# Matmuls that nobody reads in PE's waits of the five stages behind the attention block, and a key-norm floor with one input operand

**Trace summary.** The page is one execution under the profiler, slowest core; times in us unless marked ns, Lnnn a source line. Parts: engine busy times, 40 slices in busy tenths (PEclk is TensorE's granted clock), DMA queues, the critical chain, the costliest instruction groups (busy, mean ns, idle before and its releaser), DMA issues. The chain is left out here.

```text
span 1091.9 us, 20193 instructions
## 1 busy us (share of the span) xinstructions
PE 942.1 (86%) x6604; PEld 690.3 (63%) x6604; DVE 683.5 (63%) x2624; ACT 590.4 (54%) x1606; POOL 316.7 (29%) x461
## 2 busy tenths in 40 slices
PE   3999997868788888899999999997999953874898
PEld 2777774545555656677777777774777742473558
DVE  2556556676667676565666655653856577886631
ACT  2777775556667666666666666552333312552321
POOL 0333335655444552123233323334000000000090
PEclk9999998889999998999999999997999986897699
DMA  8300000000000000000000500002000040000000
GB/s 281 114 2 2 1 2 1 1 20 1 2 1 1 1 2 1 1 2 2 2 2 18 233 2 2 2 2 58 2 1 1 1 174 0 1 1 23 1 1 20
DMA packets 15548, 26.71 MB, mean 24 GB/s; under 512 B 2347, under 2 KB 12630, under 8 KB 14678
## 3 DMA queue, kind: packets, MB, share of 16 engines
q1 hardware_dynamic: 14934, 23.85, 6.2%
q0 software_dynamic: 512, 1.58, 0.7%
HBM read 24.90 MB, written 0.52 MB: 23 GB/s over the span
## 5 line engine op out<-in xcount | busy, mean ns | idle before, releaser
L309 POOL TENSOR_SCALAR arena<-arena,recip 128x256 f32<-128x256 f32 (+3 forms) x384 | 200.6, 536 | 438.0 <-DVE recip L272 437.9
L244 ACT ACTIVATE arena<-arena,negmax 128x256 f32<-128x256 f32 (+3 forms) x384 | 208.5, 544 | 74.0 <-DVE negmax L289 73.2
L201 PE MATMUL ps<-ident,arena 128*128 128x128 f32 x960 | 152.8, 281 | 15.5 <-DVE arena L264 12.1
L201 PEld LDWEIGHTS ps<-ident,arena 128*128 128x128 f32 x960 | 113.5, 143 | 67.3 <-issue 55.4
L289 DVE CUSTOM_DVE_ANT_0 arena<-ps,kmask_all 128x512 f32<-128x512 f32 x128 | 87.9, 691 | 92.5 <-PE ps L189 91.2
L189 PE MATMUL ps<-arena 64*128 64x256 f32 (+2 forms) x768 | 99.4, 378 | 4.3 <-DVE negmax L289 3.6
L213 PE MATMUL ps<-arena 128*64 128x128 f32 (+1 forms) x1280 | 98.6, 292 | 0.0
L213 PEld LDWEIGHTS ps<-arena 128*64 128x64 f32 x1280 | 70.5, 137 | 31.7 <-issue 25.9
L289 DVE CUSTOM_DVE_ANT_0 arena<-ps,mask 128x256 f32<-128x256 f32 x128 | 48.7, 422 | 66.2 <-PE ps L189 44.7
L264 DVE COPY arena<-ps 128x512 f32<-128x512 f32 (+1 forms) x128 | 83.4, 652 | 3.1 <-PE ps L201 3.0
L1376 ACT ACTIVATE arena<-ps 128x512 f32<-128x512 f32 x72 | 42.9, 597 | 71.0 <-PE ps L1335 71.0
(11 more groups left out here) (317 smaller groups left out, 1814.9 us busy)
## 6 DMA issues: line engine op xcount, KB each, us to landing
experts<-in_fc SPq DMA_DIRECT2D x1, 2304.0 KB, 10.4
experts<-in_proj SPq DMA_DIRECT2D x1, 2304.0 KB, 14.0
experts<-in_inter SPq DMA_DIRECT2D x1, 2048.0 KB, 10.2
experts<-in_output SPq DMA_DIRECT2D x1, 2048.0 KB, 15.6
arena<-in_L_ffn_wqkv SPq DMA_DIRECT2D x2, 768.0 KB
rows<-in_rows SPq DMA_DIRECT2D x1, 1090.0 KB, 6.7
arena<-in_L_xattn_Wkv SPq DMA_DIRECT2D x1, 1024.0 KB, 7.9
arena<-in_L_ffn_w SPq DMA_DIRECT2D x2, 341.0 KB
```

The source lines that it names most:

```text
L201: last = nc.tensor.transpose(net.ps[:, self.turn_bank + u % 2, dst:dst + P], net.probs[:, u % 4, src:src + P], net.ident[:])
L244: nc.scalar.activation(x, x, ACT.Exp, bias=net.negmax[:, u % 4, i:i + 1], scale=-1.0, accum_out=net.sums[:, u % 4, i:i + 1]).then_inc(self ...
L309: nc.gpsimd.tensor_scalar(x, x, net.recip[:, u % 4, i:i + 1], 1.0, ALU.mult, ALU.mult).then_inc(self.normed, 1)
```

**Old kernel.**

- time, median of 3 (lowest to highest): 1095.25 us (1094.72 to 1098.78)
- profiled execution: its time, its span: 1093.7 us, 1091.9 us
- mean granted clock of PE: 0.939
- busy: PE, DVE, ACT, POOL: 942.1, 683.5, 590.4, 316.7 us

**Task.**

```python
x = x + L0_xattn(layernorm(x), ctx);  x = x + L0_ffn(layernorm(x))      # L0_ffn: 2 layers of local attention + MLP
x = x + L1_xattn(ctx, layernorm(x));  x = x + L1_ffn(layernorm(x))      # 8 experts, top 2, and a shared one
x = x + L2_xattn(layernorm(x), ctx);  x = x + L2_ffn(layernorm(x))      # window of 3 rows; 4 experts, top 2
x = x + L3_xattn(layernorm(x), ctx);  x = x + L3_ffn(layernorm(x))      # causal; 8 experts, top 1, capacity 128
# inside the local attention of L0_ffn:
def l2norm(t):
    return t / jnp.clip(jnp.linalg.norm(t, axis=-1, keepdims=True), 1e-12)
```

**Change tried.** A helper issues n matmuls of the identity with a 128 x 256 table into a PSUM bank that nobody reads. They are put at the head of each of the five stages, ahead of and behind waits for the variance (`var_ready`), into two waits of layer 2's attention, ahead of layer 2's expert jobs and at the end of that stage. In the local attention the floor becomes a maximum over two neighbouring values, the sum and a constant 1e-24 written once, and the factor 2^30 moves into the scale of ScalarE's Ln and the Newton step's constant.

```diff
-        def seed(cols, var_ready, i, seed_ready):
+        def seed(cols, var_ready, i, seed_ready, scale=1.0):
...
-            link(nc.scalar.activation(net.lnv[:, cols], net.veps[:, cols], ACT.Ln))
+            link(nc.scalar.activation(net.lnv[:, cols], net.veps[:, cols], ACT.Ln, scale=scale))
...
-            link(nc.vector.scalar_tensor_tensor(t, y, -0.5 * factor, y, ALU.mult, ALU.mult))
+            link(nc.vector.scalar_tensor_tensor(t, y, -0.5 * factor ** 3, y, ALU.mult, ALU.mult))
...
-            nc.vector.scalar_tensor_tensor(net.veps[:, self.front_cols], net.ssq[:, 0:NT, :].rearrange("p t h -> p (t h)"), 1e-24,
-                                           net.unit[:], ALU.max, ALU.mult).then_inc(self.front_var, 1)
+            nc.vector.reduce_max(net.veps[:, self.front_cols], net.ssq[:].rearrange("p t h k -> p (t h) k"), AX.X).then_inc(self.front_var, 1)
...
+def keep_busy(nc, net, bank, n):
+    for _ in range(n):
+        nc.tensor.matmul(net.ps[:, bank, 0:S], net.ident[:], net.iota[:], start=True, stop=True)
... layer 1's experts
             pe.wait_ge(net.w1f_loaded, net.w1f_count)
+            keep_busy(nc, net, 4, 4)
+            pe.wait_ge(var_ready, 1)
+            keep_busy(nc, net, 4, 3)
             pe_turn_half(pe, 0)
... layer 2's attention
+            keep_busy(nc, net, IDLE, 3)
+            pe.wait_ge(var_ready, 1)
+            keep_busy(nc, net, IDLE, 3)
...
+            for t in range(1, T):
+                pe.wait_ge(dots_done, t + 1)
+                keep_busy(nc, net, IDLE, 2)
...
                     last.then_inc(mix_turned, 1)
+                    if t < T - 2:
+                        keep_busy(nc, net, IDLE, 2)
... layer 2's experts
+            keep_busy(nc, net, 0, 6)
+            pe.wait_ge(var_ready, 1)
+            keep_busy(nc, net, 0, 6)
             pe.wait_ge(rows_ready, 1)
...
             pe.wait_ge(hid_copied, T)
+            keep_busy(nc, net, 7, 2)
...
+            keep_busy(nc, net, 7, 13)
... layer 3's attention
+            keep_busy(nc, net, 0, 3)
+            pe.wait_ge(var_ready, 1)
+            keep_busy(nc, net, 0, 4)
... layer 3's experts
             pe.wait_ge(w_res, 32)
+            keep_busy(nc, net, 7, 3)
+            pe.wait_ge(var_ready, 1)
+            keep_busy(nc, net, 7, 7)
+            pe.wait_ge(var_ready, 2)
+            keep_busy(nc, net, 7, 4)
...
+                    if n == 1:
+                        pe.wait_ge(var_ready, 4)
+                        keep_busy(nc, net, 7, 3)
                     pe.wait_ge(rows_ready, n + 1)
```

More of the change, by code:

```diff
@@ L730, in between @@
                                (-4, 0, lambda i: rows(i, 0)), (-4, 2, lambda i: rows(i, 1)), (8, 2, copy_h), (9, 0, gate),
-                               (-3, 2, lambda i: seed(self.front_cols, self.front_var, i, self.front_seed)), (-2, 2, copy_v),
+                               (-3, 2, lambda i: seed(self.front_cols, self.front_var, i, self.front_seed, 2.0 ** 30)), (-2, 2, copy_v),
                                (-2, 2, lambda i: copy_q(i, 0)), (-1, 0, lambda i: copy_q(i, 1))))
@@ L794, in sum_squares @@
             dve.wait_ge(self.squares_ready, NT * i + t + 1)
-            nc.vector.reduce_sum(net.ssq[:, t, :], m["squares"][:, t, :].rearrange("p (h d) -> p h d", d=DH), AX.X).then_inc(self.summed, 1)
+            nc.vector.reduce_sum(net.ssq[:, t, :, 0], m["squares"][:, t, :].rearrange("p (h d) -> p h d", d=DH), AX.X).then_inc(self.summed, 1)
         def norms_in(i):
             dve.wait_ge(self.summed, NT * (i + 1))
-            nc.vector.scalar_tensor_tensor(net.veps[:, self.front_cols], net.ssq[:, 0:NT, :].rearrange("p t h -> p (t h)"), 1e-24,
-                                           net.unit[:], ALU.max, ALU.mult).then_inc(self.front_var, 1)
+            nc.vector.reduce_max(net.veps[:, self.front_cols], net.ssq[:].rearrange("p t h k -> p (t h) k"), AX.X).then_inc(self.front_var, 1)
         def norms_out(i):
@@ L1481, in _ @@
         def _(pe):
+            IDLE = 7
+            keep_busy(nc, net, IDLE, 3)
+            pe.wait_ge(var_ready, 1)
+            keep_busy(nc, net, IDLE, 3)
             for j in range(halves):
@@ L2131, in _ @@
             nc.vector.memset(net.ones[:], 1.0)
-            nc.vector.memset(net.unit[:], 2.0 ** 30)
+            nc.vector.memset(net.ssq[:, :, :, 1], 1e-24)
             nc.vector.memset(net.ones_b[:], 1.0)
@@ L2234, in program @@
         net.share, net.ident = sb("share", [P, 2]), sb("ident", [P, P])
-        net.unit = sb("unit", [P, 16 * NT])
         net.next_row, net.next_tile = sb("next_row", [P, P]), sb("next_tile", [P, P])
@@ L2246, in program @@
         net.negmax, net.sums, net.recip = (sb(n, [P, 4, 2]) for n in ("negmax", "sums", "recip"))
-        net.ssq, net.rnorm = sb("ssq", [P, LT, 16]), sb("rnorm", [P, LT, 16])
+        net.ssq, net.rnorm = sb("ssq", [P, NT, 16, 2]), sb("rnorm", [P, LT, 16])
         net.s6, net.vals, net.relation, net.comb = sb("s6", [P, T, 2, WIN]), sb("vals", [P, T, 5]), sb("relation", [P, T, 5]), sb("comb", [P, T, 8])
```

**Outcome.** Faster: a run takes 0.96% less time than it did.

The changed kernel takes 1085.04 us (median of four, 1083.12 to 1087.60) against 1095.72 us for the kernel before beside it: a ratio of 0.9904, 95% interval 0.9883 to 0.9925, or 10.5 us less by the ratio (10.7 between the medians). Its profiled execution has a span of 1082.6 us and a mean granted clock of 0.973 (0.939 before).

A forecast was written before the change was run, and what follows sets the result against it. Behind the attention block, PE's idle norm chains halve its clock, slowing the first matmuls on the path to the end. Full clock gives 11.0 us and the norm floor 1.5: 1083 us predicted, between 1078 and 1089.

The forecast's parts named there:

- 11.0 us of clock: Stages behind the attention block: added matmuls fill PE's waits, so the first real matmuls run at full clock; 11.0 us over five stages.
- the norm floor: Local attention's 32-column operation: 1.39 to about 0.2 us, eight times; little on the path since GpSimd's scaling waits anyway; 1.5 us.
- The first stage: Layer 1's experts: full clock saves about 2.3 us on eight matmuls and 1.4 on transposes and logits ahead; 3.7 us.
- Layer 2's attention: The first half's output products, 3.39 against 2.05 us, delay the second half's; full clock gives 1.7 us.
- a few tenths: Blocks of three to seven added matmuls fit between variance and first rows; no more than a few tenths of delay.
- Layer 3's attention: Full clock in this stage gives 1.0 us; no further detail stated.
- Layer 3's experts: Six matmuls at 7.67 us, mostly at a clock of 0.50, with transposes and logits: full clock gives 3.2 us.
- Layer 2's experts: Columns come sooner, but VectorE's second norm holds the statistics back, so full clock gives 1.4 us.
- eight times: The norm floor's operation of 32 columns was expected to shorten from 1.39 to about 0.2 us at eight occurrences.

**Why the prediction was right in total, and wrong stage by stage.**

The prediction was 1083 us, 12 us less, from 11.0 us of clock and 1.5 us of the norm floor. Measured were 1085.04 us, 10.5 us less. That the total came this close is in part luck: timed one by one, the added matmuls gave 6.1 us where 11.0 were forecast and the floor 2.8 where 1.5 were, and within the stages a term that was too small stood against three that were too large. The main cause of the gain is the one that it named: PE's granted clock in the stages behind the attention block. With the added matmuls alone the kernel took 1088.79 us (ratio 0.9944, about 6.1 us less). With each of them cut from 256 to 8 columns, and the new floor kept, it took 1092.51 us (0.9977), the same as with the floor alone, 1091.54 us (0.9974). Number, places and waits of the added instructions were the same, so only their columns, and with them the clock, can carry it. Over layer 1's first expert products the granted clock was 1.00 with full ones and 0.72 with thin ones (windows of the two kernels, the clock is the third number from the end):

```profile
746.00:754.00 8.00, 8.00 (x28) 4.18 (x28) 4.67 (x7) 4.47 (x8) 4.73 (x5) 1.00 0.65 158
```

```profile
748.00:758.00 10.00, 10.00 (x21) 4.95 (x22) 4.15 (x6) 4.07 (x7) 3.90 (x5) 0.72 0.44 111
```

**The first stage was sized right.** The prediction took 2.3 us for the eight first products of layer 1's experts and 1.4 for the transposes and logits ahead of them. The products went from 9.43 to 7.11 us, the head from 10.43 to 9.10 (from the stage's first matmul to the first product), and the stage from 142.72 to 139.08 us. In one of the five executions with full added matmuls the clock fell all the same and the stage took 140.79. This is how such a term is to be worked out: the same instruction was in the same trace at both levels of the clock, 1.2 and 2.4 GHz.

**Layer 2's attention lost instead of gaining.** The prediction gave it 1.7 us, on the ground that the filler would hold the clock under the first half's output products. The two times that it named, 3.39 and 2.05 us, differ by 1.34 only; nothing accounts for the rest. The stage went from 38.42 to 39.67 us. Two steps failed. The clock did not hold: those products took 3.60 us, behind a wait of 1.74 us for ScalarE. What decides this is open. In two of the five executions with full added matmuls they took 2.05 us behind a wait of 1.50, and in these two the clock had fallen and come back under the added matmuls just ahead; in the three others it had been full under them. And the claim that the filler costs a few tenths was wrong here. The filler behind the fifth and sixth row tile is issued after these products, when the rows have long been mixed, so it delays the last transposes. With it left out there and the clock at half as before, the stage took 38.32 us; with it left out and the clock full, 36.82 against 38.10 with it. It cost 1.3 us. Only the order of the instructions on PE was needed to see this ahead.

**Layer 3's attention gave back what its head gained.** The prediction gave it 1.0 us. The stage took 20.34 us before and 20.44 after. Its last 24 products, kernel before:

```profile
1000.65 2.84 PE L1794 MATMUL ps<-arena 128*128 128x128 f32 x24
```

and kernel after, then its windows of 4 us around them (busy time of PE, PEld, DVE, ACT and POOL, granted clock, DMA):

```profile
992.68 3.90 PE L1820 MATMUL ps<-arena 128*128 128x128 f32 x24
```

```profile
988.00:992.00 4.00, 2.68 (x12) 1.22 (x10) 3.75 (x23) 3.35 (x13) 0.00 (x0) 0.94 0.00 0
992.00:996.00 4.00, 4.00 (x24) 3.80 (x24) 0.83 (x2) 1.06 (x3) 0.00 (x0) 0.64 0.00 0
```

In all five executions with full added matmuls these last products took 3.8 to 4.0 us, in the three others 2.84. A softmax that is short of work does not explain this alone. In the trace before, the clock came back at 994.9 us, just ahead of the second half's scores (1.58 us, at full clock), and PE went through the same transposes of the softmax, as sparsely (2.69 of 4 us busy), at full clock, and kept it:

```profile
995.00 1.58 PE L1782 MATMUL ps<-ctxT_all,arena 128*128 128x128 f32 x8 [0.68 <-ACT arena L1805]
```

```profile
996.00:1000.00 4.00, 2.69 (x14) 1.27 (x12) 3.75 (x24) 3.35 (x14) 0.00 (x0) 1.00 0.00 0
```

With the new floor alone, and with thin added matmuls, the clock came back later, in the softmax itself, and held too. In the changed kernel it was full from the head of the stage on and fell at the softmax's end. Filling three more gaps ahead of the scores did not change it (20.44 and 20.35 us). What would hold the clock through the softmax stays open.

**Layer 3's experts: a new limit, and a trace taken for the rule.** The prediction gave 3.2 us; the stage went from 86.58 to 84.19. What stands ahead of the six products became 1.66 us shorter, but these then ran into ScalarE and gained only 0.71 us (7.67 to 6.96, the wait included): its activation table comes in behind the exponential, and PE waits for the first activation (kernel after, ScalarE).

```profile
1017.05 1.28 ACT L2005 ACT_TABLE_LOAD   x1
1018.35 1.84 ACT L2005 ACTIVATE arena<-ps,cols 128x512 f32<-128x512 f32 x3
```

In that load PE's wait of 1.30 us lies. Moreover the 86.58 us of the trace before were the longest of three: with unchanged code in this stage the kernel with the floor alone took 84.83 us, and the one with thin matmuls 84.62. With full ones it took 84.14 to 84.22 in five executions.

**Layer 2's experts gained about as forecast:** 1.4 us predicted, 63.02 to 61.76 in the pair. The two other executions without an effective filler took 64.36 and 64.98 us, so the mean gain is larger, about 2.4.

**The norm floor was undersized: 1.5 us predicted, 2.8 us measured** (ratio 0.9974). In the traces the expert stage began at 740.8 us in both executions with the old floor, at 736.2 to 738.5 in six with the new one, and at 737.46 in that of the changed kernel, 3.4 us earlier. The prediction looked at one of eight places, where PE waited for GpSimd, whose scaling could not start sooner. The gain lies at three later ones. At the first of them PE waits for VectorE. Kernel before, DVE and PE:

```profile
271.61 1.35 DVE L799 SCALAR_TENSOR_TENSOR veps<-ssq,unit 128x32 f32<-128x32 f32 x1
...
272.89 1.25 DVE L848 SCALAR_TENSOR_TENSOR arena<-ps,cols,arena 128x256 f32<-128x256 f32 x3
...
274.19 1.60 PE L662 MATMUL ps<-arena 128*128 128x128 f32 x12 [1.45 <-DVE arena L848]
```

Kernel after:

```profile
271.83 0.22 DVE L799 TENSOR_REDUCE veps<-ssq 128x32 f32<-128x64 f32 x1
271.97 1.25 DVE L847 SCALAR_TENSOR_TENSOR arena<-ps,cols,arena 128x256 f32<-128x256 f32 x3
...
273.28 1.60 PE L662 MATMUL ps<-arena 128*128 128x128 f32 x12 [0.31 <-DVE arena L847]
```

The gate products of the MLP stand behind the floor in VectorE's order, and PE's wait for them falls from 1.45 to 0.31 us. In the four rounds of the pipeline that follow, PE of the kernel before did not wait for VectorE: its first MLP products (twelve records) ran at half clock and made it late itself. With the new floor they were still slow in two of the rounds (4.42 and 4.13 us), where 0.1 us each is gained, and at full clock in the two others. One of these, before and after:

```profile
359.40 4.54 PE L654 MATMUL ps<-arena 128*128 128x256 f32 x12 [1.99 <-ACT arena L717]
```

```profile
358.30 2.86 PE L654 MATMUL ps<-arena 128*128 128x256 f32 x12 [1.99 <-ACT arena L717]
```

From these products to those of the next round it takes 30.5 us with the old floor, whether they run at full clock or at half, 30.4 with the new floor and half clock, and 29.4 with the new floor and full clock. So in these traces the floor buys its 1.1 us only where PE's clock is full, and three such places make the 3.4 us of the trace. The later two came with a clock that the old floor's executions did not have: there these products took 4.54 us in all four rounds of both, and 2.86 us in the last two rounds of all six with the new floor (in one of the six the clock fell just ahead of the last of them, and that round took 30.5 us again). Why the clock came back is not shown.

In the trace before, the six old floors that met GpSimd's addition took 1.32 to 1.39 us, those that met none 0.19 and 0.20, and the new one with a single input 0.22 in every case. The Trainium skill, page "SBUF — State Buffer", section "Who interferes with whom", says that a VectorE operation with two inputs in SBUF contends with a GpSimd operation that reads SBUF, and one with a single input outside the two-port modes does not. By that rule the old floor waits and the new one does not; the trace agrees. The prediction's "eight times" was six, since two of the old floors met no addition.

Added up over the executions, the added matmuls gave 3.3 us in layer 1's experts, 2.4 in layer 2's and 1.2 in layer 3's, and cost 0.2 in layer 2's attention and 0.5 in layer 3's (means of those with full ones and the stage's own code unchanged, less the mean of the three without). That sums to 6.2 us, where the timing gave 6.1. The prediction's 11.0 us of clock were too many by the two attention stages (2.7 us forecast, 0.7 lost) and by layer 3's experts (3.2 forecast, 1.2 measured), and too few by 1.0 in layer 2's experts; its 1.5 us for the floor were too few.

**What to carry to other kernels.**

Where a trace shows the same matmul at both clock levels, work in PE's waits buys the difference, but only as far as the next engine lets PE run, and only if the filler has columns. Put filler ahead of a wait that is known to be long; filler behind products and ahead of transposes whose inputs are ready is on the path. Filler that is there does not mean a clock that holds: look at the matmuls behind it in each trace. Take the stage lengths of more than one execution before a term of one or two microseconds is read from them, and when an operation of a second engine is shortened, look at everything that stands behind it in its order, at each place where it occurs.

**What the runs showed that I had not expected.**

- The clock is no function of the code. Without effective added matmuls layer 3's experts took 86.58, 84.83 and 84.62 us and layer 2's experts 63.02, 64.36 and 64.98, with the same code in the first two of each three; with full ones layer 3's experts took 84.14 to 84.22. The filler made that stage steadier, but not the launch, whose four times still lie 4.5 us apart. The Trainium skill, page "TensorE: Matmul & The Clock Gate", section "What's actually happening", says that the gate's monitor runs freely and does not start anew with a kernel, so that the number of slow matmuls changes from run to run. The executions here agree: with the same code, the second half's scores of layer 3's attention took 1.58 us in the execution of the kernel before and 2.93 in that of the floor alone.
- The clock can go to half just as solid work begins. In the execution with the added matmuls alone it fell at 750.1 us, 0.2 us into back-to-back products, after gaps of 1.79, 0.66 and 0.68 us between the added matmuls, the transposes and the logits. It stayed at half while PE was busy without a pause, and these products took 8.81 us instead of 7.11.
- The same sparse work can keep the clock or lose it. In layer 3's softmax PE was busy 2.69 of 4 us before and 2.68 after, at full clock in both; before, the clock stayed, and after, it fell at the end. What differs is what PE had done ahead of it.
- An edit on VectorE may move TensorE's clock. With the new floor the first MLP products of two rounds ran at full clock in six executions of six, with the old one in neither of two. No run holds everything else and shows how the one leads to the other.
